# Engine orders of a fused attention and local-attention kernel made anew, with a switch time for each shape of the PE array and newly read durations

## The edit

No instruction of the program is added, taken away or altered: the inputs of the scheduler are. `SWITCH`, the time that a step of PE waits when it changes the shape of the array, was 97 ns for every shape and becomes 97 to 200 ns by the shape that the step enters. `SHY`, a further reluctance to change shape, goes from 0 to 100 ns. `PULL` goes from 0.00835 to 0.01273. The durations of some steps are changed, and the biases in `HURRY` are set anew. The orders of all engines and the PSUM banks that the steps take follow from these.

```diff
-SWITCH, TABLES, SHY, PULL = 97, 1283, 0, 0.00835
-HURRY = {("act", "a_k"): -100, ("act", "a_q"): 100, ("act", "a_turn"): -100, ("act", "a_value"): 200, ("act", "b_exp"): -400,
-         ("act", "b_gelu"): 1500, ("act", "b_h"): 300, ("act", "b_turn_qk"): 100, ("dve", "a_y"): -100, ("dve", "b_gate"): 900,
-         ("dve", "b_h"): 100, ("dve", "b_norm"): 200, ("dve", "b_turn_qk"): 200, ("dve", "b_w2"): 500,
-         ("dve", "end_stats"): -300, ("dve", "tables"): 1700, ("pe", "b_ffn"): 100, ("pe", "b_scores"): 100,
-         ("pe", "b_turn_qk"): 100, ("pool", "a_deviation"): -100, ("pool", "a_norm"): 100, ("pool", "a_scale"): 100,
-         ("pool", "b_deviation"): -100, ("pool", "end"): 900, ("pool", "end_deviation"): -1800, ("pool", "x_res"): 900}
+SWITCH, TABLES, SHY, PULL = {"128x128": 200, "64x128": 150, "128x64": 119, "64x64": 97}, 1283, 100, 0.01273
+HURRY = {("act", "a_k"): 250, ("act", "a_q"): 450, ("act", "a_turn"): 50, ("act", "a_value"): 600, ("act", "b_exp"): -400,
+         ("act", "b_gelu"): 1500, ("act", "b_h"): 5200, ("act", "b_turn_f"): -50, ("act", "b_turn_qk"): 100, ("dve", "a_y"): -50,
+         ("dve", "b_gate"): 450, ("dve", "b_h"): 100, ("dve", "b_max"): -200, ("dve", "b_turn_k"): 50, ("dve", "b_turn_qk"): 400,
+         ("dve", "b_w2"): 450, ("dve", "b_wo"): 50, ("dve", "end_stats"): -450, ("dve", "tables"): -600, ("pe", "a_k"): 50,
+         ("pe", "a_scores"): 250, ("pe", "b_scores"): 200, ("pe", "b_turn_p"): 100, ("pe", "b_turn_qk"): 100,
+         ("pool", "a_deviation"): -100, ("pool", "a_norm"): 950, ("pool", "a_scale"): 100, ("pool", "b_deviation"): -50,
+         ("pool", "b_inverse_k"): 850, ("pool", "b_norm"): 12550, ("pool", "end"): -800, ("pool", "end_deviation"): -1600,
+         ("pool", "x_res"): -300}
...
-                step("pe", "a_scores", u, 1.66 * np_ * K + 85,
+                step("pe", "a_scores", u, 1.66 * np_ * K + 64,
...
-                step("pe", "a_value", u, np_ * (i + 1) * 231, [...], COLS,
+                step("pe", "a_value", u, np_ * (i + 1) * 218.5, [...], COLS,
...
-            step("dve", "b_length_" + s, k, 735, [...])
-            step("pool", "b_inverse_" + s, k, 1470, [...])
-            step("pool", "b_rotated_" + s, k, 1010, [...])
+            step("dve", "b_length_" + s, k, 797, [...])
+            step("pool", "b_inverse_" + s, k, 1616, [...])
+            step("pool", "b_rotated_" + s, k, 1229, [...])
...
-            step("dve", "b_max", (*k, s), 840, [...])
-            step("act", "b_exp", (*k, s), 1540, [...], "exp")
+            step("dve", "b_max", (*k, s), 1075, [...])
+            step("act", "b_exp", (*k, s), 1555, [...], "exp")
...
-            step("dve", "b_stats", g, 520 * GROUP, [...])
+            step("dve", "b_stats", g, 539 * GROUP, [...])
...
                     if s.mode.split()[0] != mode:
-                        start += SWITCH
+                        start += SWITCH[s.mode.split()[0]]
                         shy = SHY
```

More of the change, by code:

```diff
@@ L142, in make_plan @@
                 step("dve", "a_turn", u, copy_ns("dve", np_ * K), [("pe", "a_turn", u)])
-                step("pe", "a_value", u, np_ * (i + 1) * 231, [("act", "a_turn", u), ("dve", "a_turn", u), ("dve", "a_v", t)], COLS,
+                step("pe", "a_value", u, np_ * (i + 1) * 218.5, [("act", "a_turn", u), ("dve", "a_turn", u), ("dve", "a_v", t)], COLS,
                      [[("act", "a_value", u)]])
@@ L169, in make_plan @@
         for s in "kq":
-            step("dve", "b_length_" + s, k, 735, [("act", "b_square_" + s, k), before and ("pool", "b_inverse_" + s, before)])
-            step("pool", "b_inverse_" + s, k, 1470, [("dve", "b_length_" + s, k), before_2 and ("act", "b_exp", (*before_2, 1))])
-            step("pool", "b_rotated_" + s, k, 1010, [("dve", "b_turn_" + s, k)])
+            step("dve", "b_length_" + s, k, 797, [("act", "b_square_" + s, k), before and ("pool", "b_inverse_" + s, before)])
+            step("pool", "b_inverse_" + s, k, 1616, [("dve", "b_length_" + s, k), before_2 and ("act", "b_exp", (*before_2, 1))])
+            step("pool", "b_rotated_" + s, k, 1229, [("dve", "b_turn_" + s, k)])
         step("pool", "b_unit", k, 1010, [("pool", "b_inverse_k", k), ("pool", "b_rotated_k", k)])
@@ L180, in make_plan @@
         for s in range(2):
-            step("dve", "b_max", (*k, s), 840, [("pe", "b_scores", k), ("pool", "b_inverse_q", k), before_2 and ("pe", "b_turn_p", before_2)])
-            step("act", "b_exp", (*k, s), 1540, [("dve", "b_max", (*k, s))], "exp")
+            step("dve", "b_max", (*k, s), 1075, [("pe", "b_scores", k), ("pool", "b_inverse_q", k), before_2 and ("pe", "b_turn_p", before_2)])
+            step("act", "b_exp", (*k, s), 1555, [("dve", "b_max", (*k, s))], "exp")
         step("dve", "b_inverse", k, 110, [("act", "b_exp", (*k, 1))])
@@ L195, in make_plan @@
             g = (l, n // GROUP)
-            step("dve", "b_stats", g, 520 * GROUP, [("sp", "b_shift", ahead), ("sp", "b_shift", k), ("pe", "b_turn_f", group_2)])
+            step("dve", "b_stats", g, 539 * GROUP, [("sp", "b_shift", ahead), ("sp", "b_shift", k), ("pe", "b_turn_f", group_2)])
             step("pool", "b_deviation", g, 800, [("dve", "b_stats", g)])
```

## What the kernel has to compute

```python
# part a
q, k, v = resid @ W_Q, resid @ W_K, resid @ W_V          # 16 heads, 8 groups, 64 wide
probs = softmax(where(causal, q k^T / 8, -1e6))
x = layernorm(x + (probs @ v) @ W_out + b_out)
# part b, two layers
h = shift_token(x);  q, k, v = split(h @ wqkv)           # 8 heads, 64 wide
q, k = rotary_xpos(l2norm(q) * qs, l2norm(k) * ksc)
x = x + local_attention(q, k, v) @ wo                    # own window and the one before
h = layernorm(shift_token(x)) * lg + lb
a, g = split(h @ w1 + b1);  x = x + (a * gelu(g)) @ w2 + b2
# end
out = layernorm(x + part_b(x))
```

## Where the time went without the edit

| | before |
|---|---|
| time, median of 3 runs | 1214.71 us (1214.54 to 1214.9) |
| profiled execution: time, span | 1216.7 us, 1214.9 us |
| PE busy | 1170.2 us (96%), 15424 instructions |
| PE weight loads busy | 904.0 us (74%) |
| DVE busy | 1033.3 us (85%) |
| ACT busy | 995.4 us (82%) |
| POOL busy | 969.5 us (80%) |
| chain that ended last | PE 56%, POOL 24%, DVE 11%, issue 7%, ACT 2% |

### Profiler output for the unedited kernel

The page is one execution under the profiler, slowest core; times in us unless marked ns, Lnnn a source line. Parts: engine busy times, 40 slices in busy tenths (PEclk is TensorE's granted clock), DMA queues, the critical chain, the costliest instruction groups (busy, mean ns, idle before and its releaser), DMA issues.

```text
span 1214.9 us, 40994 instructions
## 1 busy us (share of the span) xinstructions
PE 1170.2 (96%) x15424; PEld 904.0 (74%) x15424; DVE 1033.3 (85%) x3938; ACT 995.4 (82%) x3096; POOL 969.5 (80%) x957
## 2 busy tenths in 40 slices
PE   8999999999999999999999999999999999999885
PEld 7777777787777777887777877778777878786653
DVE  6798798889988899789889898888898888978883
ACT  6797988888877989897888888879889798976772
POOL 2778797779875898698968698876897789888983
PEclk9999999999999999999999999999999999999998
DMA  6001010001010101010100101010010010001010
GB/s 218 18 12 25 11 39 13 17 19 23 21 27 16 29 22 22 18 24 21 23 24 15 28 18 30 16 26 12 21 22 9 20 30 18 21 19 30 14 30 17
DMA packets 31061, 31.49 MB, mean 26 GB/s; under 512 B 12561, under 2 KB 21393, under 8 KB 30737
## 3 DMA queue, kind: packets, MB, share of 16 engines
q1 hardware_dynamic: 30432, 28.08, 9.3%
q10 hardware_dynamic: 432, 0.79, 0.2%
HBM read 9.98 MB, written 2.10 MB: 10 GB/s over the span
## 4 chain that ended last, share of the span: by engine, by line
PE 56%; POOL 24%; DVE 11%; issue 7%; ACT 2%; DMA 0%; POOLq 0%; DVEq 0%; ACTq 0%
PE psum L589 8%; PE psum L616 8%; POOL r L1134 5%; PE psum L602 5%; PE psum L740 4%; POOL rnorm L1151 4%; PE psum L625 3%; PE psum L564 3%; PE psum L689 3%; PE psum L724 3%; PE psum L717 3%; POOL r L1157 3%; POOL b_prob L1164 3%; POOL prob L1114 3%; POOL rnorm L1147 2%
## 5 line engine op out<-in xcount | busy, mean ns | idle before, releaser
L784 ACT ACTIVATE prob<-prob,negmax 128x512 f32<-128x512 f32 (+3 forms) x512 | 285.6, 561 | 14.3 <-DVE negmax L922 12.5
L922 DVE CUSTOM_DVE_ANT_0 prob<-psum,causal 128x512 f32<-128x512 f32 (+3 forms) x512 | 231.1, 483 | 5.6 <-PE psum L589 4.8
L1114 POOL TENSOR_SCALAR prob<-prob,rowinv 128x384 f32<-128x384 f32 (+1 forms) x256 | 161.1, 642 | 63.1 <-DVE rowinv L928 62.8
L839 ACT ACTIVATE b_prob<-b_prob,b_negmax 128x128 f32<-128x128 f32 x512 | 200.3, 397 | 2.3 <-DVE b_negmax L995 2.1
L1134 POOL TENSOR_TENSOR r<-r 128x512 f32<-128x512 f32 x128 | 162.6, 1274 | 24.5 <-DVE r L961 24.1
L589 PE MATMUL psum<-k_t,q_t 64*128 64x384 f32 (+3 forms) x1024 | 177.1, 451 | 1.2 <-DVE prob_t L934 0.7
L616 PE MATMUL psum<-prob_t,v 128*64 128x128 f32 x2560 | 164.7, 276 | 0.9 <-issue 0.6
L616 PEld LDWEIGHTS psum<-prob_t,v 128*64 128x64 f32 x2560 | 137.6, 137 | 29.5 <-issue 16.9
L995 DVE CUSTOM_DVE_ANT_0 b_prob<-psum,band,rnorm 128x128 f32<-128x128 f32 x512 | 147.6, 347 | 8.1 <-PE psum L689 7.0
L1164 POOL TENSOR_TENSOR b_prob<-b_prob,b_rowinv 128x1024 f32<-128x1024 f32 x64 | 121.6, 1899 | 29.5 <-DVE b_rowinv L1015 29.4
L1117 POOL TENSOR_TENSOR prob<-prob,rowinv 128x512 f32<-128x512 f32 x96 | 97.9, 1044 | 47.6 <-DVE rowinv L928 47.5
(11 more groups left out here) (101 smaller groups left out, 2836.8 us busy)
## 6 DMA issues: line engine op xcount, KB each, us to landing
vb_mid<-vb SPq DMA_DIRECT2D x112, 128.0 KB, 2.3
x_t<-in_x_t SPq DMA_DIRECT2D x8, 256.0 KB, 2.8
x_n<-in_x SPq DMA_DIRECT2D x8, 256.0 KB, 3.0
out<-x SPq DMA_DIRECT2D x16, 128.0 KB, 1.8
x<-x SPq DMA_DIRECT2D x64, 31.8 KB
wqkv<-in_wqkv SPq DMA_DIRECT2D x1, 1536.0 KB, 11.3
x<-x SPq DMA_DIRECT2D x48, 0.2 KB
w<-in_w SPq DMA_DIRECT2D x1, 682.0 KB, 13.0
```

The lines of the kernel that those rows point to most:

```text
L784: last = af(pr, pr, ACT.Exp, bias=negmax[:, k % 4, o:o + 1], scale=-1.0, accum_out=rowsum[:, k % 4, o:o + 1])
L839: last = af(pr, pr, ACT.Exp, bias=b_negmax[:, a, o:o + 1], scale=-1.0, accum_out=b_rowsum[:, a, o:o + 1])
L922: vec.tensor_tensor_reduce(prob[:, k % PROBS, h, p * K:(p + 1) * K], bank[:, p * K:(p + 1) * K], causal[:, S - K:S], -E ** -0.5, 3.0e38, A ...
L1114: last = gp.tensor_scalar(pr, pr, rowinv[:, k % 4, h:h + 1], 1.0, ALU.mult, ALU.mult)
```

## On the chip

Run time went down by 1.1%.

The changed kernel takes 1201.41 us (median of four runs, 1199.14 to 1203.2) against 1214.62 us; the ratio is 0.9891, with a 95% interval of 0.9868 to 0.9913. The gain is 13.2 us, or 1.1%. (1214.62 us is the median of four runs of the kernel before, one more than were known when the forecast was made.) Runs of one kernel lie apart by their mean granted clock (the four of the changed kernel at 0.996 and 0.992, by 4 us), so kernels that lie close together are compared at like clock, and one run at 0.948, of a kernel with changes of shape inserted, is left aside.

What follows compares the result with a forecast made beforehand. The prediction took PE as the bound; 7 to 11 us from fewer shape changes plus 1 us at the end gave 8 to 12 us off, so about 1204.5 us, between 1192 and 1216.

Steps and rivals of the forecast that it cites:

- PE as the bound: Whole kernel: PE bounds it, busy 590.7 of 600 us from 300 to 900 us; DVE 523.1, POOL 493.0.
- Fewer changes of the array's shape: On PE: 73 of about 440 changes go, at 0.10 to 0.15 us each, saving 7 to 11 us.
- Idle time in the middle: From 300 to 900 us: only 9.3 us of PE idle time in 600 to win; nothing in the sum.
- Idle time near the end: Last 115 us, PE idle 26.9 us: 1 us gained, as new DVE and POOL durations place steps better.
- The slower outcome: PE holds a shape while POOL or DVE chains wait; middle idle doubles, end grows: about 1222 us; slower chance 0.19.

## Afterwards

### Why the time came out near the forecast, and what made it

The forecast was 1204.5 us and the measured time 1201.41 us. Its direction and its total hold; how the total splits up was wrong.

- **PE as the bound.** Right. The changed kernel's chain of waits is 88% PE, and PE's busy time (1162.7 of 1201.4 us) sets the middle.
- **Fewer changes of the array's shape.** The forecast put 7 to 11 us of the 8 to 12 here: of about 440 changes a sixth, 73, would go, at 0.10 to 0.15 us. The count before is 439, and 51 went, so that factor was too large. The price was too small by the rows: there a change costs 0.19 us on entering 128x128 (39 of the 51) and 0.15 on entering 64x128 (the other 12), since both the step that is left and the step that is entered take longer. The forecast took 0.55 us for sixteen transposes as the time without a change, but that step had itself just entered its shape, behind a step of 128x128; between like shapes it is 0.49. By the rows the 51 changes are worth about 9 us; by two kernels with 64 insertions, one changing the shape and one keeping it, which cost 17.0 and 7.5 to 8.8 us, a change costs about 0.10 us of the time, and 51 are worth 5. So the term is 5 to 9 us, as an estimate, against 7 to 11: the count was too large, and whether the price was too small (by the rows) or at its lower bound (by the timed runs) stays open.
- **Idle time in the middle.** This is the step that failed: the forecast took the 9.3 us of idle time between 300 and 900 us as hardly worth winning and put nothing into the sum. Of these 9.3 us 7.0 went; from 30 to 1100 us the idle time fell from 13.1 to 4.9 us, by 8.2. That term is about as large as the other.
- **Idle time near the end.** The forecast gave it 1 us. Behind 1100 us it went from 26.8 to 27.5 us, no gain. The end has a loss that the forecast didn't have: the mean granted clock behind 1100 us is 0.90, where it was 0.96. The lower of the two levels is then granted for about 20 us, where it was 9, and with PE busy for 73 and 77% of the stretch its matmuls at half the clock cost some 4 us more, as an estimate.
- **The slower outcome.** The forecast feared that PE would hold a shape while chains through POOL wait, and named 1222 us. It did not come in the changed kernel, but with the old durations put back it did, and worse: 376 changes of shape, the fewest of all, PE idle for 67.2 us, and 1244.3 us.

That the total came out near is in part luck: the term left out, 8.2 us of idle time, stands against losses by the clock and at both ends that were left out too.

The main cause of the measured gain is that PE waits less in the middle, by 8.2 us, and changes its array's shape 51 times less, worth 5 to 9 us. PE's idle time at the start and the end gives back 1.4 and 0.7 us, and the lower clock near the end some 4. Of the 13.5 us between the two spans 6.0 are idle time and 7.5 busy time. Without the clock's 4 us the busy time would have fallen by 11 to 12; what of this is more than the changes of shape isn't settled.

The gain in time needs several inputs of the scheduler: with the durations, the switch times or the biases undone, each by itself, more than the whole gain is lost. The newly read durations cut the waits of the steady middle: from 300 to 900 us PE idles 9.3 and 9.5 us in the two kernels with the old durations and 2.3 to 3.1 in the four with the new ones, whatever switch times and biases go with them. Over the middle as a whole, added alone to the kernel before, they take the idle time from 13.1 to 6.6 us, and taken out of the changed kernel they bring it from 4.9 to 16.5. But alone they also bring 65 more changes of shape, and the time is 1219.7 us, slower by 0.35%. With the old switch time put back into the changed kernel the order has 136 more changes of shape, and the time is 1246.1; with the old biases and pull it is 1233.7. In all three kernels with one part undone much is lost at the end: PE idles 44.0, 40.9 and 35.6 us behind 1100 us, in place of 27.5. That the biases fit only the durations and switch times that they were made for agrees with all of these runs but isn't shown by them: the new biases alone, with the old durations and switch time, weren't tried, and which single bias matters at the end stays open. In the kernel with the old durations put back and in that with the old switch time one bias, that of the tables' step, was also as before, so a part of their loss may be its own.

### What to carry to other kernels

Where a scheduler with tuned biases sets the orders, treat its durations, prices and biases as one set: here corrected durations cut the waits of the steady middle in every order that was tried, but with the old biases or the old switch time the better input cost time elsewhere. Judge an order by two numbers of the trace, the idle time of the bounding engine in the steady stretch and the number of its costly changes, and not by either alone. Some microseconds of idle time spread over a busy stretch can be worth as much as a visible cost inside it. When a cost at a border is read from a timeline, read the step ahead of it and the step behind it, and compare each with the same step without the border.

### What the runs showed of the hardware

- A change of the array's shape costs time twice: the step that is left takes 94 to 100 ns longer, whichever shape is entered, and the step that is entered takes about 0.10 us longer if its shape is 128x128 and 0.05 if it is 64x128 or 128x64 (averages over the traces of the kernel before and the changed one). Together that is 0.19 and 0.15 us in the rows; an inserted change cost about 0.10 us of the time. The new plan's 200 and 150 ns for entering 128x128 and 64x128 agree with the rows, its 119 for 128x64 is below the 0.15 there, and its 97 for 64x64 can't be told apart. The Trainium skill's page "TensorEngine Tiling (Array Packing)", section "Key Properties", says that a change of tiling mode drains TensorE; the 94 to 100 ns on leaving a shape fit that, though no row shows the drain itself.
- A short f32 matmul with 64 columns runs as two matmuls in the trace and costs 0.16 us from start to start in a row of like shapes (from 388.11 to 388.27 us in the kernel with 64 such matmuls inserted), while a transpose runs as one.
- The granted clock is 1.00 in the middle of all kernels and falls in the end, where PE idles: its mean behind 1100 us is 0.90 in the changed kernel with 27.5 us of idle time there, and 0.86 with the old durations and 44.0 us, a mixture of the full 2.4 GHz and the lower level of 1.2. The amount of idle time doesn't set it alone: the kernel before has 26.8 us there and 0.96. Matmuls at the lower level are slower, as the changed kernel shows at 0.50, its clock from 1169 to 1178 us: four matmuls of L719 up to the next four take 0.12 us at full clock (from 406.08 to 406.20) and 0.21 there (from 1174.46 to 1174.67).

```profile
1169.00:1178.00 9.00, 7.43 (x72) 6.34 (x69) 2.07 (x10) 3.10 (x5) 2.95 (x4) 0.50 0.02 5
...
1174.46 0.46 PE L719 MATMUL psum<-b_prob_t,vb_mid 128*64 128x64 f32 x4
1174.67 0.46 PE L719 MATMUL psum<-b_prob_t,vb 128*64 128x64 f32 x4
```
